# Batched GNN kernel: first batch's loads, norms and splits by halves, the adj product by kind, the last projection in two banks, and new orders for both ends and the body

## Chip, cores and metric

The kernel runs on one core of a Trainium2 chip. The metric is the device time of one launch in microseconds (us): the median of several runs, lower is better.

## What is computed

Sixteen batches of 512 nodes with 256 features. Every node is used here (the mask is all ones, but the kernel reads and applies it).

```python
h = relu(layernorm(x))                       # layer 0
x = x + relu((adj @ h) @ K0)                 # rows of zeros masked
h = relu(layernorm(x))                       # layer 1
q, k, v = per head (8 heads of 64) of h @ W_qkv
attn = softmax(q k^T / 8) * 0.33 + 0.33 * adj + 0.33 * exp(-adj)
x = x + (attn @ v, heads side by side) @ W_out + b_out
```

All shapes: x (16, 512, 256), adj (16, 512, 512), W_qkv (256, 1536), W_out (512, 256), float32.

## The kernel before

**Numbers.** Nearly every product is made of float16 parts: an operand is split into a high part (its float16 cast) and a low part (the rest), and three products are added up in PSUM: high by high, high by low, low by high (the list PRODUCTS). split_mm loops over the tiles and, inside, over the three. So each product needs a cast (h_high, adj_high, p_high, hi_...) and a subtraction (h_low, adj_low, p_low, lo_...) ahead of it. p is the exponential of the scores, by head and half (256 of the 512 keys).

**Engines.** Each engine has its own list of steps in an order written by hand: first() for the front of batch 0, body(b, p) for b = 0 to 14, final(b, p) for b = 15; entries() strings them together. body(b) does the attention of batch b and, between its pieces, the front of batch f = b + 1 (norm, adj product, layer 1 norm, queries, keys, values, first maxima), and the end of batch b - 1. Nothing but semaphores ties the lists together; a step that waits holds up all that stands behind it in its list. SP issues every DMA.

**Front of a batch**, in order of dependence: x and adj arrive; statistics (norm_stats, norm_var on VectorE), the power -1/2 (norm_rstd on GpSimd), norm_bias, relu_norm on ScalarE, h_high, h_low; adj_high, adj_low; adj_h1(f, ft), two groups of 12 matmuls of 512 columns on TensorE; hi_t and lo_t (the result, transposed already); t_kernel, two groups; relu_y; add_y; the same norm for layer 1; h2_transposes, key_mean, hi_h2T, lo_h2T, mask_keys (which needs a mask row that a DMA spreads over the partitions, move_mask_bias); queries_keys and values, 12 groups of six matmuls of 512 columns. Each such group takes one of the two PSUM banks of f_ps in turn, which the pair of hi_... on ScalarE and lo_... on VectorE frees. In batch 0 the weights are split too, and turn_wv and product_wc make the combined weight wc.

**Maxima.** The softmax needs an upper bound per row of scores: maxima_steps makes rough scores from the high parts, take_maxima reduces them on VectorE, maxima_transpose turns the maxima, negate_maxima writes the row m_row, and move_maxima, a DMA of 4 KB, puts it into qb, where it becomes one more row of the score product. scores(b, p, 0, ...) and scores(b, p, 4, ...) wait for it, and for twelve DMAs (move_high, move_low) with move_bias that put queries and keys of four heads into place.

**Attention.** scores(b, p, h, half): four matmuls of 512 columns into one half of s_ps. exponentials on ScalarE, p_high on ScalarE or VectorE, p_low on VectorE (L1295) or GpSimd (L1645). attend(b, p, h, half): 24 matmuls of 65 columns into the bank o_ps. divide on VectorE frees it; pair_transposes, hi_pair_out, lo_pair_out turn two heads into a tile of oT. u_product is the (adj and exp(-adj)) part. projection(b, it), it = 0 to 3, is 18 matmuls of 256 columns into o_ps, two of them side by side; add_projection adds two to x1 and frees the bank; store sends it out.

**Order around the change.** In first(), the front's lists have all of x and adj in one load each; adj_h1(0, 0) waits for both low parts. In final() the projection of batch 15 comes after all the attends. The lists S_ORDER and S_LAST give the order of users of the two halves of s_ps (h for scores, s and f for maxima steps), by which the semaphore counts are worked out.

## Time and profile before

| | |
|---|---|
| time, median of 3 runs | 1188.62 us (1188.56 to 1188.97) |
| profiled execution: its own time | 1187.82 us |
| its span, first to last instruction | 1186.0 us |
| TensorE busy (PE) | 1149.6 us, 97% |
| VectorE (DVE) | 1026.7 us, 87% |
| ScalarE (ACT) | 860.1 us, 73% |
| GpSimd (POOL) | 543.2 us, 46% |

PE is the matmuls, PEld the loading of weights, which runs beside them; SPq is SyncE issuing DMAs. L12 is line 12 of the kernel. Times are us from the start of the span; "[5.45 <-POOL h_s L1622]" is idle time of the engine just before, and what ended it. PEclk is the granted clock of TensorE as a share of full speed.

### The profile page before, as it was taken

What the parts mean: (1) busy time and instruction counts of PE and PEld (TensorE: products, weight loads), DVE (VectorE), ACT (ScalarE), POOL (GpSimd) and SP (SyncE); (2) the same over time, 40 slices, a digit from 0 to 9 for tenths busy, and PEclk for the clock granted to TensorE, in tenths of its full rate; (3) what the DMA queues carried; (4) which work ended last, traced back from release to release, by engine and by line L of the source; (5) the groups of instructions that cost most, each with busy time, mean ns of one, the idle gap of its engine ahead of it and who ended that gap; (6) DMA issues with size and microseconds to landing.
All of it is one profiled execution on the core that took longest, in us unless ns stands there. A gap on an engine that the chain in (4) does not pass through costs nothing.

```text
span 1186.0 us, 28989 instructions
## 1 busy us (share of the span) xinstructions
PE 1149.6 (97%) x11708; PEld 684.8 (58%) x11708; DVE 1026.7 (87%) x1734; ACT 860.1 (73%) x1303; POOL 543.2 (46%) x273
## 2 busy tenths in 40 slices
...
DMA packets 85892, 90.70 MB, mean 76 GB/s; under 512 B 8576, under 2 KB 77312, under 8 KB 85760
## 3 DMA queue, kind: packets, MB, share of 16 engines
...
## 4 chain that ended last, share of the span: by engine, by line
PE 68%; DVE 23%; issue 4%; ACT 3%; POOL 1%; DMA 1%; ACTq 0%; SPq 0%; DVEq 0%
PE f_ps L469 30%; PE o_ps L469 11%; DVE p_s L1295 9%; PE s_ps L571 5%; PE s_ps L593 4%; PE s_ps L595 4%; PE o_ps L614 4%; PE o_ps L618 4%; PE o_ps L616 3%; DVE p_s L1291 2%; ACT p_s L964 2%; PE m_ps L628 2%; DVE stats L1177 2%; DVE hT L1211 1%; POOL rstd L1618 1%
## 5 line engine op out<-in xcount | busy, mean ns | idle before, releaser
L1645 POOL TENSOR_TENSOR p_s<-p_f,p_s 128x1024 f16<-128x1024 f32 x126 | 274.6, 2196 | 453.2 <-DVE p_s L1291 240.4
L1285 DVE TENSOR_REDUCE maxima<-s_ps 128x2 f32<-128x1024 f32 x256 | 304.8, 1218 | 20.9 <-PE s_ps L571 20.9
L955 ACT ACTIVATE p_f<-s_ps 128x1024 f32<-128x1024 f32 x256 | 255.1, 1017 | 14.1 <-PE s_ps L595 14.1
L964 ACT ACTIVATE p_s<-p_f 128x1024 f16<-128x1024 f32 x204 | 208.2, 1050 | 7.9 <-PE o_ps L618 5.0
L614 PE MATMUL o_ps<-vh,p_s 128*128 128x65 f16 x2048 | 200.9, 194 | 0.6 <-DVE o_pair L1314 0.6
L618 PE MATMUL o_ps<-vh,p_s 128*128 128x65 f16 x2048 | 200.9, 193 | 0.0
L616 PE MATMUL o_ps<-vl,p_s 128*128 128x64 f16 x2048 | 200.7, 192 | 0.0
L614 PEld LDWEIGHTS o_ps<-vh,p_s 128*128 128x128 f16 x2048 | 186.7, 98 | 18.2 <-DVE o_pair L1314 1.3
L616 PEld LDWEIGHTS o_ps<-vl,p_s 128*128 128x128 f16 x2048 | 185.6, 98 | 16.8
L593 PE MATMUL s_ps<-qa,ka 128*128 128x512 f16 x512 | 194.3, 379 | 0.7 <-issue 0.6
L595 PE MATMUL s_ps<-qb,km 66*128 66x512 f16 x512 | 194.5, 380 | 0.0
L618 PEld LDWEIGHTS o_ps<-vh,p_s 128*128 128x128 f16 x2048 | 185.5, 97 | 0.0
L469 PE MATMUL f_ps<-hT,wqkv 128*128 128x512 f16 x768 | 181.5, 379 | 1.8 <-DVE slab L1212 0.6
L1295 DVE TENSOR_TENSOR p_s<-p_f,p_s 128x1024 f16<-128x1024 f32 x130 | 154.3, 1218 | 1.5
L879 ACT ACTIVATE slab<-f_ps 128x512 f16<-128x512 f32 x128 | 77.4, 605 | 86.5 <-PE f_ps L469 86.3
L1212 DVE SCALAR_TENSOR_TENSOR slab<-f_ps,slab 128x512 f16<-128x512 f32 x128 | 87.6, 685 | 50.6 <-ACT slab L879 48.8
L469 PEld LDWEIGHTS f_ps<-hT,wqkv 128*128 128x128 f16 x768 | 70.9, 97 | 95.4 <-issue 16.6
L1622 POOL TENSOR_TENSOR h_s<-h_f,h_s 128x1024 f16<-128x1024 f32 x32 | 68.3, 2133 | 92.3 <-ACT h_s L971 87.6
L879 ACT ACTIVATE uT<-f_ps 128x512 f16<-128x512 f32 x32 | 19.1, 596 | 109.9 <-PE o_ps L469 69.9
L469 PE MATMUL f_ps<-adjT,h_s 128*128 128x512 f16 x384 | 90.1, 385 | 5.5 <-POOL h_s L1622 5.5
L469 PE MATMUL o_ps<-wo,oT 128*128 128x256 f16 x768 | 94.5, 273 | 0.5 <-DVE oT L1320 0.5
L469 PE MATMUL f_ps<-wqkv,hT 128*128 128x512 f16 x384 | 91.2, 380 | 0.7 <-DVE slab L1212 0.4
...
## 6 DMA issues: line engine op xcount, KB each, us to landing
adj_sb<-in_adj SPq DMA_DIRECT2D x16, 1024.0 KB, 5.9
qa<-slab SPq DMA_DIRECT2D x128, 128.0 KB
ka<-slab SPq DMA_DIRECT2D x128, 128.0 KB
xin<-in_x SPq DMA_DIRECT2D x16, 512.0 KB, 6.9
...
out<-x SPq DMA_DIRECT2D x15, 512.0 KB, 3.0
...
```

The lines of the kernel that those rows point to most:

```text
L469: last = nc.tensor.matmul(dst, lhs(a, i), rhs(c, i), start=open_group and n == 0, stop=close_group and n == len(steps) - 1)
L593: nc.tensor.matmul(s_ps[:, half, k, :], ka[:, h, cols], qa[:, h, :], start=True, stop=False)
L595: last = nc.tensor.matmul(s_ps[:, half, k, :], km[0:DH + 2, h, cols], qb[0:DH + 2, h, :], start=False, stop=True)
L614: nc.tensor.matmul(dst, hi, vh[:, p, jt, h, 0:DH + 1], start=jt == 0 and it == 0, stop=False, skip_group_check=True)
L616: nc.tensor.matmul(dst[:, 0:DH], hi, vl[:, p, jt, h, :], start=False, stop=False, skip_group_check=True)
L618: last = nc.tensor.matmul(dst, lo, vh[:, p, jt, h, 0:DH + 1], start=False, stop=jt == NT - 1, skip_group_check=True)
L879: nc.scalar.activation(dst, f_ps[:, i % 2, :], ACT.Copy, scale=scale, **more).then_inc(f_hi, 1)
L955: nc.scalar.activation(p_f[:, h % 2, half, :].rearrange("p (k n) -> p k n", k=2), s_ps[:, half], ACT.Exp, scale=DH ** -0.5).then_inc(s_fre ...
L964: nc.scalar.activation(p_s[:, h % 2, half, HI, :], p_f[:, h % 2, half, :], ACT.Copy).then_inc(p_hi[half][h % 2], 1)
L1285: nc.vector.reduce_max(maxima[:, h:h + 2, it], s_ps[:, j % 2], AX_X).then_inc(s_free[j % 2], 1)
L1295: nc.vector.tensor_tensor(p_s[:, h % 2, half, LO, :], p_f[:, h % 2, half, :], p_s[:, h % 2, half, HI, :], ALU.subtract).then_inc(p_lo[half ...
L1645: nc.gpsimd.tensor_tensor(p_s[:, h % 2, half, LO, :], p_f[:, h % 2, half, :], p_s[:, h % 2, half, HI, :], ALU.subtract).then_inc(p_lo[half ...
```

## The change

Five things. (1) Batch 0's x and adj are loaded in halves (load_x0, load_adj0), its norms are made by halves (half_norm_var, half_norm_rstd, half_norm_bias), and its h and adj are split by halves. (2) The adj product is done by kind: adj_product(f, ft, n) does the four tiles of one of the three PRODUCTS, so the high by high part waits for no low part. (3) The last batch's projection is done by project_last(b, half, part), into the two banks of f_ps: part 0 from uT, parts 1 to 4 from one tile of oT each; add_last adds a bank. (4) adj_low moves from GpSimd to VectorE in the body, so does h_low of layer 0, and three more p_low go to GpSimd. (5) first(), body() and final() get new orders on all engines, SP's among them. The diff, cut (new semaphores and small guards are left out; context lines in a moved list are cut too):

```diff
 def load_adj(f):
     wait(sp, adj_sum, NT * f)
-    wait(sp, adj_lo, 2 * f)
+    for half in range(2):
+        sp.wait_ge(adj0_lo[half], 1)
+    wait(sp, adj_lo, 2 * f - 2)
...
+def load_x0(half):
+    ts = slice(2 * half, 2 * half + 2)
+    src = x[0].rearrange("(t p) f -> p t f", p=P)[:, ts, :]
+    sp.dma_start(xin[:, ts, :], src).then_inc(x_half if half == 0 else x_loaded, 16)
...
 def move_mask_bias(f, p):
-    if f == 0:
+    if f < 2:
         sp.wait_ge(bias_stored, 16)
...
 def first():
-    load_x(0)
-    load_adj(0)
-    load_k0()
+    load_x0(0)
+    load_x0(1)
+    load_adj0(0)
     load_ident()
     load_mask_rows()
+    load_adj0(1)
+    load_qkv()
     load_out()
-    load_qkv()
-    load_b()
+    load_k0()
+    load_x(1)
     store_mask_bias()
     move_mask_bias(0, 0)
-    move_bias(0, 1)
+    move_mask_bias(1, 1)
     move_bias(0, 0)
+    move_high(0, 0)
+    load_b()
     load_adj(1)
-    load_x(1)
-    move_high(0, 0)
-    move_mask_bias(1, 1)
     move_low(0, 0)
     move_maxima(0, 0, 0)
+    move_bias(0, 1)
     move_high(0, 1)
     move_low(0, 1)
...
     before, load = after_first(b), has_load(b)
     if before:
         store(b - 1, 1 - p)
+    move_bias(b + 1, 0)
     move_maxima(b, p, 1)
-    if load:
-        load_adj(b + 2)
-    move_bias(b + 1, 0)
     move_high(b + 1, 0)
+    move_low(b + 1, 0)
     if load:
         load_x(b + 2)
-    move_low(b + 1, 0)
+        move_mask_bias(b + 2, p)
+        load_adj(b + 2)
+    move_maxima(b + 1, 1 - p, 0)
     move_bias(b + 1, 1)
-    move_maxima(b + 1, 1 - p, 0)
-    if load:
-        move_mask_bias(b + 2, p)
     move_high(b + 1, 1)
     move_low(b + 1, 1)
...
+def adj_product(f, ft, n):
+    a, c = PRODUCTS[n]
+    if f and ft == 0:
+        if n == 0:
+            pe.wait_ge(h_hi, 2 * f + 1)
+            pe.wait_ge(adj_hi, 2 * f)
+        elif n == 1:
+            pe.wait_ge(adj_lo, 2 * f)
+        else:
+            pe.wait_ge(h_lo, 2 * f + 1)
+    bank = f_bank(f, F_T + ft) if n == 0 else f_ps[:, (F_T + ft) % 2, :]
+    for i in range(NT):
+        if f == 0 and i % 2 == 0:
+            if n == 0:
+                pe.wait_ge(*((h0_hi, 1) if i == 0 else (h_hi, 1)))
+                pe.wait_ge(adj0_hi[i // 2], 1)
+            elif n == 1:
+                pe.wait_ge(adj0_lo[i // 2], 1)
+            else:
+                pe.wait_ge(*((h0_lo, 1) if i == 0 else (h_lo, 1)))
+        last = nc.tensor.matmul(bank, h_s[:, a, i, ft * P:(ft + 1) * P], adjT[:, c, i, :],
+                                start=n == 0 and i == 0, stop=n == 2 and i == NT - 1)
+    if n == 2:
+        last.then_inc(f_full, 1)
 def adj_h1(f, ft):
-    if ft == 0:
-        pe.wait_ge(adj_lo, 2 * (f + 1))
-        pe.wait_ge(h_lo, 2 * f + 1)
-    bank = f_bank(f, F_T + ft)
-    split_mm(bank, lambda a, i: h_s[:, a, i, ft * P:(ft + 1) * P],
-             lambda c, i: adjT[:, c, i, :], NT).then_inc(f_full, 1)
+    for n in range(len(PRODUCTS)):
+        adj_product(f, ft, n)
...
+def project_last(b, half, part):
+    dst = f_ps[:, half, :].rearrange("p (k n) -> p k n", k=2)
+    if part == 0:
+        both_evacuated(b, F_U + 1)
+        pe.wait_ge(f_free[half], f_count(b, F_U + half))
+    else:
+        pe.wait_ge(m_free, m_pair(b, part - 1) + 1)
+    for k in range(2):
+        rows = slice((2 * half + k) * P, (2 * half + k + 1) * P)
+        tiles = range(KT) if part == 0 else (part - 1,)
+        for i in tiles:
+            for n, (a, c) in enumerate(PRODUCTS):
+                lhs = uT[:, a, i, rows] if part == 0 else oT[:, a, i, rows]
+                rhs = wc[:, c, i, :] if part == 0 else wo[:, c, i, :]
+                last = nc.tensor.matmul(dst[:, k, :], lhs, rhs,
+                                        start=part == 0 and k == 0 and i == 0 and n == 0,
+                                        stop=part == PAIRS and n == len(PRODUCTS) - 1,
+                                        skip_group_check=True)
+    if part == PAIRS:
+        last.then_inc(o_full, 1)
...
 def first():
     turn_mask()
-    adj_h1(0, 0)
-    adj_h1(0, 1)
     sum_nodes()
+    sum_batches()
+    adj_product(0, 1, 0)
+    adj_product(0, 0, 0)
+    adj_product(0, 0, 1)
+    adj_product(0, 1, 1)
+    adj_product(0, 0, 2)
+    adj_product(0, 1, 2)
+    t_kernel(0, 0)
+    t_kernel(0, 1)
     turn_wv()
-    t_kernel(0, 0)
-    sum_batches()
...
+    maxima_steps(0, 0, 0, 0)
...
-    maxima_steps(0, 0, 0, 0)
...
+    maxima_steps(0, 0, 0, 1)
...
-    maxima_steps(0, 0, 0, 1)
...
+    queries_keys(0, 3, Q)
...
-    queries_keys(0, 3, Q)
...
 def final(b, p):
...
+    attend(b - 1, q, HEADS - 1, 1)
...
-    attend(b - 1, q, HEADS - 1, 1)
+    pair_transposes(b - 1, PAIRS - 1)
+    maxima_steps(b, p, 1, 0)
+    u_product(b, 0)
...
-    pair_transposes(b - 1, PAIRS - 1)
-    u_product(b, 0)
-    maxima_steps(b, p, 1, 0)
...
+    u_product(b, 1)
+    maxima_steps(b, p, 1, 2)
...
-    maxima_steps(b, p, 1, 2)
+    scores(b, p, 2, 0)
+    scores(b, p, 2, 1)
...
-    scores(b, p, 2, 0)
-    scores(b, p, 2, 1)
-    maxima_transpose(b, 1)
+    scores(b, p, 3, 0)
...
-    scores(b, p, 3, 0)
+    maxima_transpose(b, 1)
...
+    scores(b, p, 5, 0)
...
-    scores(b, p, 5, 0)
...
+    scores(b, p, 7, 0)
     attend(b, p, 4, 1)
     pair_transposes(b, 1)
-    scores(b, p, 7, 0)
+    project_last(b, 0, 0)
     scores(b, p, 7, 1)
+    project_last(b, 0, 1)
     attend(b, p, 5, 0)
     attend(b, p, 5, 1)
-    u_product(b, 1)
+    project_last(b, 1, 0)
     attend(b, p, 6, 0)
     attend(b, p, 6, 1)
     pair_transposes(b, 2)
+    project_last(b, 1, 1)
+    project_last(b, 1, 2)
     attend(b, p, 7, 0)
     attend(b, p, 7, 1)
+    project_last(b, 0, 2)
     pair_transposes(b, PAIRS - 1)
-    projection(b, 0)
-    projection(b, 1)
-    projection(b, 2)
-    projection(b, 3)
+    project_last(b, 0, 3)
+    project_last(b, 1, 3)
+    project_last(b, 0, 4)
+    project_last(b, 1, 4)
...
+def adj0_high(half):
+    act.wait_ge(adj_half if half == 0 else adj_loaded, 16)
+    jts = slice(2 * half, 2 * half + 2)
+    nc.scalar.activation(adjT[:, HI, jts, :], adj_sb[:, jts, :], ACT.Copy).then_inc(adj0_hi[half], 1)
...
 def first():
-    adj_high(0, 0)
-    adj_high(0, 1)
+    adj0_high(0)
...
+    adj0_high(1)
...
+    adj_exponential(0, 0)
+    adj_exponential(0, 1)
...
-    adj_exponential(0, 0)
-    high_qkv(K)
...
+    adj_exponential(0, 2)
...
-    copy_wvT()
-    high_qkv(V)
-    adj_exponential(0, 1)
+    adj_exponential(0, 3)
+    high_qkv(K)
...
+    copy_wvT()
...
-    adj_exponential(0, 2)
+    high_qkv(V)
...
-    adj_exponential(0, 3)
...
-    mean_scaled(0)
-    g_high(0, 0)
...
-    high_wc()
...
+    g_high(0, 0)
+    g_high(0, 1)
...
-    g_high(0, 1)
...
+    high_wc()
+    mean_scaled(0)
...
 def body(b, p):
     f, q = b + 1, 1 - p
     before = after_first(b)
     adj_high(f, 0)
-    adj_exponential(f, 0)
     if before:
         hi_pair_out(b - 1, PAIRS - 1)
     exponentials(b, 0, 0)
     exponentials(b, 0, 1)
+    adj_exponential(f, 0)
+    adj_high(f, 1)
+    relu_norm(f, q, 0, 0)
+    adj_exponential(f, 1)
+    p_high(b, 0, 1)
     p_high(b, 0, 0)
-    adj_exponential(f, 1)
-    relu_norm(f, q, 0, 0)
-    p_high(b, 0, 1)
-    adj_high(f, 1)
+    relu_norm(f, q, 0, 1)
     hi_u(b, 0)
-    adj_exponential(f, 2)
-    relu_norm(f, q, 0, 1)
     h_high(f, 0)
     exponentials(b, 1, 0)
     exponentials(b, 1, 1)
+    p_high(b, 1, 0)
+    adj_exponential(f, 2)
     hi_u(b, 1)
...
+    negate_maxima(b, 1)
...
 def _(dve):
 def norm_stats(f, p, layer, half):
     if layer == 0:
-        dve.wait_ge(x_loaded, 16 * (f + 1))
+        if f == 0 and half == 0:
+            dve.wait_ge(x_half, 16)
...
+def half_norm_var(layer, half):
+    dve.wait_ge(ln_stats, 2 * layer + half + 1)
+    ts = slice(2 * half, 2 * half + 2)
+    for t in (2 * half, 2 * half + 1):
+        last = nc.vector.bn_aggr(meanvar[:, t, :], stats[:, t, :])
+    last.then_inc(half_aggr, 1)
+    dve.wait_ge(half_aggr, 2 * layer + half + 1)
+    last = nc.vector.tensor_scalar(var_eps[:, ts], meanvar[:, ts, 1], EPS, None, ALU.add)
+    last.then_inc(half_var if half == 0 else ln_var, 1)
...
+def adj0_low(half):
+    dve.wait_ge(adj0_hi[half], 1)
+    jts = slice(2 * half, 2 * half + 2)
+    nc.vector.tensor_tensor(adjT[:, LO, jts, :], adj_sb[:, jts, :], adjT[:, HI, jts, :],
+                            ALU.subtract).then_inc(adj0_lo[half], 1)
...
+def h0_high(half):
+    dve.wait_ge(ln_relu, 2 * half + 2)
+    ts = slice(2 * half, 2 * half + 2)
+    nc.vector.tensor_copy(h_s[:, HI, ts, :], h_f[:, ts, :]).then_inc(h0_hi if half == 0 else h_hi, 1)
...
+def add_last(b, p, half):
+    dve.wait_ge(o_full, O_USES * b + HEADS + half + 1)
+    dve.wait_ge(b_added, b + 1)
+    rows = slice(2 * half, 2 * half + 2)
+    nc.vector.scalar_tensor_tensor(x1[:, p, rows, :], f_ps[:, half, :].rearrange("p (t n) -> p t n", t=2),
+                                   1 / W_SCALE, x1[:, p, rows, :], ALU.mult, ALU.add).then_inc(o_free, 1)
...
 def first():
     constants()
     norm_stats(0, 0, 0, 0)
+    half_norm_var(0, 0)
     norm_stats(0, 0, 0, 1)
-    norm_var(0, 0)
-    norm_bias(0, 0)
+    half_norm_bias(0, 0)
     cast_mask()
-    adj_low(0, 0)
-    adj_low(0, 1)
-    h_high(0, 0)
+    half_norm_var(0, 1)
     spread_mask()
-    low_qkv(Q)
+    half_norm_bias(0, 1)
+    h0_high(0)
+    sum_mask()
+    adj0_low(1)
+    h0_high(1)
+    h0_low(0)
+    adj0_low(0)
+    adj_parts(0, 0)
+    adj_parts(0, 1)
+    count_nodes()
+    any_nodes()
+    h0_low(1)
     low_kernel()
+    bias_mask()
     scale_wo()
     lo_t(0, 0)
+    rows_used(0)
     lo_t(0, 1)
-    sum_mask()
-    count_nodes()
-    rows_used(0)
     high_wo()
-    adj_parts(0, 0)
+    adj_parts(0, 2)
+    low_qkv(Q)
     add_y(0, 0, 0)
     norm_stats(0, 0, 1, 0)
     add_y(0, 0, 1)
...
 def body(b, p):
...
+    adj_low(f, 0)
+    if before:
...
+    take_maxima(b, 1, 0)
...
-    norm_var(f, 0)
-    take_maxima(b, 1, 0)
-    norm_bias(f, 0)
-    adj_parts(f, 0)
-    adj_parts(f, 1)
...
+    norm_var(f, 0)
...
+    norm_bias(f, 0)
...
+    p_low(b, 0, 1)
+    take_maxima(b, 1, 4)
+    take_maxima(b, 1, 5)
+    lo_u(b, 0)
...
-    take_maxima(b, 1, 4)
-    take_maxima(b, 1, 5)
-    p_low(b, 0, 0)
-    lo_u(b, 0)
-    rows_used(f)
+    mask_u(b, 1)
+    h_low(f, 0)
+    adj_low(f, 1)
...
-    mask_u(b, 1)
...
+    adj_parts(f, 0)
+    rows_used(f)
...
-    p_low(b, 1, 0)
-    p_low(b, 1, 1)
-    p_high(b, 2, 1)
+    p_low(b, 2, 1)
...
-    p_low(b, 2, 1)
...
-    p_low(b, 2, 0)
+    adj_parts(f, 1)
+    adj_parts(f, 2)
...
+def half_norm_rstd(layer, half):
+    pool.wait_ge(half_var if half == 0 else ln_var, layer + 1)
+    ts = slice(2 * half, 2 * half + 2)
+    nc.gpsimd.tensor_tensor(rstd[:, ts], var_eps[:, ts], minus_half[:, ts],
+                            ALU.pow).then_inc(half_rstd if half == 0 else ln_rstd, 1)
...
 def first():
...
-    norm_rstd(0, 0)
-    h_low(0, 0)
-    norm_rstd(0, 1)
+    half_norm_rstd(0, 0)
+    half_norm_rstd(0, 1)
+    half_norm_rstd(1, 0)
+    half_norm_rstd(1, 1)
...
+    h_low(0, 1)
+    g_low(0, 1)
...
-    g_low(0, 1)
...
 def body(b, p):
     f, q = b + 1, 1 - p
-    adj_low(f, 0)
     norm_rstd(f, 0)
-    p_low(b, 0, 1)
-    adj_low(f, 1)
-    h_low(f, 0)
+    p_low(b, 0, 0)
+    p_low(b, 1, 0)
+    p_low(b, 1, 1)
+    p_low(b, 2, 0)
     p_low(b, 3, 1)
     norm_rstd(f, 1)
     p_low(b, 5, 0)
     p_low(b, 5, 1)
+    add_b(f, q)
     p_low(b, 6, 0)
+    p_low(b, 7, 1)
+    p_low(b, 6, 1)
+    p_low(b, 7, 0)
+    g_low(f, 0)
+    g_low(f, 1)
     h_low(f, 1)
...
-def final(b, p):
-    p_low(b, 0, 1)
-    p_low(b, 0, 0)
-    p_low(b, 1, 1)
-    p_low(b, 1, 0)
-    p_low(b, 5, 0)
-    p_low(b, 7, 1)
```

## Rows read from the trace of the kernel before

**Rows 1.** Busy time of each engine, mean clock and DMA share in stretches of the span.
```profile
core 0: us, PE busy (x) PEld busy (x) DVE busy (x) ACT busy (x) POOL busy (x), PEclk, DMA share, GB/s
0.00:14.95 14.95, 0.33 (x1) 0.21 (x2) 7.78 (x21) 6.75 (x14) 5.14 (x7) 1.00 0.76 277
...
26.85:31.89 5.04, 0.00 (x1) 0.01 (x1) 3.57 (x16) 4.05 (x8) 1.01 (x1) 0.74 0.00 0
...
60.11:74.78 14.67, 11.04 (x46) 3.96 (x45) 13.77 (x24) 10.95 (x19) 8.95 (x5) 0.88 0.47 109
74.78:1126.25 1051.47, 1047.57 (x10807) 624.85 (x10806) 927.87 (x1562) 792.34 (x1196) 505.37 (x251) 1.00 0.31 75
...
1169.20:1182.80 13.60, 10.63 (x124) 8.71 (x124) 4.49 (x10) 1.79 (x3) 0.61 (x1) 1.00 0.06 20
...
210.10:281.35 71.25, 71.00 (x732) 42.34 (x732) 63.05 (x107) 53.56 (x81) 34.23 (x18) 1.00 0.33 77
```

**Rows 2.** All of TensorE's waits from 133 to 1126 us: total, times, longest.
```profile
PE s_ps L593 <- issue: 0.6, 1, 0.6
PE m_ps L526 <- DVE h_s L1204: 0.2, 1, 0.2
```

**Rows 3.** Front in order of time, VectorE and GpSimd: start, length, what, idle before.
```profile
4.79 1.41 DVE L1177 BATCH_NORM_STATS2 stats<-xin 128x6 f32<-128x256 f32 x4 [1.41 <-DMA xin<-in_x]
...
6.97 1.03 POOL L1618 TENSOR_TENSOR rstd<-var_eps,minus_half 128x4 f32<-128x4 f32 x1 [4.45 <-DVE var_eps L1187]
...
12.69 2.12 POOL L1622 TENSOR_TENSOR h_s<-h_f,h_s 128x1024 f16<-128x1024 f32 x1 [4.69 <-DVE h_s L1204]
```

**Rows 4.** Front in order of time, TensorE.
```profile
14.95 7.34 PE L469 MATMUL f_ps<-adjT,h_s 128*128 128x512 f16 x24 [5.45 <-POOL h_s L1622]
...
31.89 2.17 PE L511 MATMUL f_ps<-ident,h_f 128*128 128x128 f32 x8 [5.04 <-ACT h_f L871]
...
38.74 2.75 PE L469 MATMUL f_ps<-hT,wqkv 128*128 128x512 f16 x12
```

**Rows 5.** DMA issues of the first 16 us: size each, us from issue to landing.
```profile
adj_sb<-in_adj SPq DMA_DIRECT2D x1, 1024.0 KB, 6.3
xin<-in_x SPq DMA_DIRECT2D x1, 512.0 KB, 4.0
```

**Rows 6.** Groups of instructions of one pass, 204.3 to 275.55 us: count, busy us, mean ns.
```profile
L1645 POOL TENSOR_TENSOR p_s<-p_f,p_s 128x1024 f16<-128x1024 f32 x8 | 17.4, 2192 | 28.3 <-DVE p_s L1291 14.4 <-ACT p_s L964 13.9
...
L1295 DVE TENSOR_TENSOR p_s<-p_f,p_s 128x1024 f16<-128x1024 f32 x8 | 9.5, 1217 | 0.1
```

**Rows 7.** DMA issues of the whole execution, from the page.
```profile
adj_sb<-in_adj SPq DMA_DIRECT2D x16, 1024.0 KB, 5.9
...
qb<-m_row SPq DMA_DIRECT2D x32, 4.0 KB, 1.7
```

**Rows 8.** Last batch in order of time, GpSimd, VectorE and TensorE.
```profile
1145.21 2.14 POOL L1645 TENSOR_TENSOR p_s<-p_f,p_s 128x1024 f16<-128x1024 f32 x1 [7.88 <-DVE p_s L1291]
...
1145.65 2.26 DVE L1262 COPY_PREDICATED f_ps<-mask_all,mean_col 128x512 f32<-128x512 uint16 x1
...
1170.47 0.69 DVE L1262 COPY_PREDICATED f_ps<-mask_all,mean_col 128x512 f32<-128x512 uint16 x1
...
1181.26 1.47 PE L469 MATMUL o_ps<-wo,oT 128*128 128x256 f16 x12
```

**Rows 9.** TensorE's waits from 1166 us to the end.
```profile
PE m_ps L628 <- DVE o_pair L1314: 0.9, 1, 0.9
PE o_ps L469 <- DVE x L1328: 0.8, 1, 0.8
PE o_ps L614 <- DVE o_pair L1314: 0.6, 1, 0.6
PE o_ps L469 <- DVE oT L1320: 0.5, 1, 0.5
```

**Rows 10.** End of a pass in order of time: the maxima's DMA, the next scores.
```profile
268.62 0.56 SPq L377 DMA_DIRECT2D qb<-m_row  x1
...
271.00 0.38 PE L593 MATMUL s_ps<-qa,ka 128*128 128x512 f16 x1
```

More of the change, by code:

```diff
@@ L1090, in body @@
                 relu_y(f, 1)
-                exponentials(b, 4, 1)
                 hi_pair_out(b, 0)
                 exponentials(b, 4, 0)
+                exponentials(b, 4, 1)
+                adj_exponential(f, 3)
                 p_high(b, 4, 0)
```

203 lines of the change are left out of this document (112 added, 91 removed).

## Prediction

> **What bounds the kernel now.** I read the stretches first, then TensorE's waits, then the two ends in order of time. From 74.78 to 1126.25 us TensorE is busy for 1047.57 of 1051.47 us at full clock [rows 1], and in all of 133 to 1126 us only two waits of it are recorded, 0.8 us together [rows 2]. One pass is 71.25 us with TensorE busy for 71.00 [rows 1]. So the fourteen full passes of the loop body are bound by TensorE's own work. An edit there can lose time and hardly win any. What is idle lies elsewhere: about 14.6 us before the first product, 5.04 us without a matmul at 26.85 and a clock of 0.74 on average there, 3.6 us (and a clock of 0.88) in the start of the first body from 60.11 to 74.78, and 3.0 us among the last matmuls [rows 1]. The profiled execution took 1187.82 us with a span of 1186.0; the median of the runs is 1188.62, 0.8 above it, and I add that at the end.
>
> **The front.** Before, the first product waits for h_low, the GpSimd subtraction that starts at 12.69 [rows 3]; that waits for the whole chain of x, norm, relu, with ScalarE splitting all of adj ahead of relu. The product starts at 14.95 and its 24 matmuls take 7.34 us, where twelve at full clock take 2.75 (the first queries, at 38.74) [rows 4]: 1.9 us go to the lower of the two clock levels after the idle start, nine or so matmuls at twice their time.
>
> Now x comes in halves. The whole x landed 4.0 us after an issue at 0.73 [rows 5]; the first half I put at 3.8. Statistics of a half are 0.7 (half of 1.41), aggregate, epsilon 0.4, so GpSimd's power starts at 5.2. On four columns it took 1.03 [rows 3]; two columns have no row: between 0.5 and 1.0, and I take 1.0. Bias at 6.4. The first half of adj (third in the queue instead of all of it second) is there at about 5.7, so ScalarE splits it to 6.7, relu of half 0 to 7.9, second adj half (adj landed 6.3 after 1.23, and the same bytes stand before it) to 8.9, relu of half 1 to 10.1. VectorE has h0_high(0) at 9.0, sum_mask at 9.75, adj0_low(1) to 10.9 (1.22 each as L1295 [rows 6]), h0_high(1) 11.25, h0_low(0) and adj0_low(0) to 13.1, two adj_parts, count_nodes and any_nodes to 15.6, h0_low(1) to 16.2.
>
> On TensorE sum_batches, now ahead of the products, waits for sum_mask, so the first product starts at 10.1. The eight matmuls high by high and the next eight run while VectorE still makes low parts; the same nine are slow again, 1.9 us. The last of each low group wait for h0_low(1), 16.2. End 17.8 against 22.3: 4.5 us won, where the start alone is 4.9 earlier. The first products before the low parts is what adj_product by kind buys.
>
> Next: hi_t (0.6), lo_t (0.69), then two t_kernel groups from 19.4, which keep their length of 1.4 each: last matmul 22.1 instead of 26.85. Then turn_wv (1.07) stands there rather than ahead of them. Layer 1's norms are by halves too, so the chain of add_y, statistics, power (1.01) and bias runs for half 0 while the second half of y is made (relu_y 22.3 to 23.1, add_y 24.0, statistics of half 0 in between, power 24.6 to 25.6 and 25.7 to 26.7): relu of half 0 starts at 25.8, of half 1 at 27.0, the first transposes at 26.4 against 31.89 [rows 4], 5.5 won. TensorE is idle 3.2 us there. In the old gap of 5.04 the clock fell (0.74); I assume it does here too and give nothing for it. product_wc then starts at 29.2 and ends at 33.5, against 38.74 [rows 4] for the first queries: 5.2 won. Under it lies mask_keys, which needs bias_moved. That transfer is now behind load_x(1), which itself waits for both add_y (24.0): mask bias stored by 28, mask there at about 31.3, mask_keys 31.4 to 32.6. If x(1)'s 512 KB took 1 us more, it would start to show.
>
> From the first queries to the first scores: 21.37 us before. The matmuls are 18.2 (eight groups of queries and keys and four of values, 12 x 6 x 0.216 = 15.6; four maxima steps 2.4; a transpose 0.2), and each group waits for its bank, which lo_pair or lo_values frees one group later: 2.5 us of that, 3.2 before. So 20.7. But maxima_transpose(0, 0) now has one queries_keys group behind it (1.4 us) instead of two, and the row of maxima still needs 0.25 on ScalarE and 1.7 from issue to landing [rows 7]; that puts a new wait of about 1.3 us before scores(0, 0). First scores at 55.6 instead of 60.11: **4.5 us** won. Bounds 3 and 6.
>
> **The start of the first body.** 14.67 us with 11.04 busy [rows 1]: maxima_steps wait for the exponentials, then for take_maxima, and the clock of 0.88 takes at most 14.67 x 0.12 = 1.8. ScalarE's adj_exponential is moved behind the exponentials (0.7 sooner), VectorE gets adj_low ahead of the statistics (under the scores). I get 2.9 idle instead of 3.6; the clock may or may not fall again. Between 0.7 and 0.7 + 1.8 = 2.5; the stall of up to 1.5 us that let the clock fall gets shorter, so I take **1.9 us**, nearer to the upper end.
>
> **The body.** Counts are unchanged: GpSimd has 8 p_low and VectorE 8 now [rows 6]; after, 11 and 5, and VectorE has both adj_low and h_low(f, 0) instead. Both engines, and ScalarE with 13 p_high, keep their sums. What matters is lateness. By walking a body's queues with these durations, adj_low(f, 1) is done about 0.8 us before the second kind of product asks for it, mask_keys about 0.1 us late for queries_keys, adj_low(f, 0) fits between divide and lo_pair_out if adj is there. On SP's queue move_maxima(b, 1) now stands behind move_bias(b+1, 0), which waits for scores(b, 3): 0.65 and 1.7 [rows 7] after them the row is there, and t_kernel and pair_transposes cover 3.3; 0.9 left. I put 0.5 us over all bodies as loss, bounds -2 and +14 (rival A).
>
> One thing speaks against more GpSimd work. COPY_PREDICATED of the same shape took 2.26 us when it met a GpSimd subtraction that ran from 1145.21 to 1147.35, and 0.69 us alone [rows 8]. So a VectorE operation that meets one of the three more p_low can cost up to 1.6 us on VectorE, and nothing where it doesn't wait. In my walk adj_parts(f, 0) meets p_low(b, 1, 1); it would end at most 1.6 us later, divide(b, 0) with it, and attend(b, 1, 0) asks for that divide about 0.9 us after even this: hidden. If that cover were gone, 0.7 us a body. The Trainium skill (SBUF — State Buffer, Who interferes with whom) has it as a lock on a shared pair of ports, taken for the whole instruction, also by VectorE operations with two SBUF inputs; by that rule adj_parts pays the whole 1.6, and the trace agrees for the one form shown.
>
> **The end.** Before, four waits, 0.9, 0.8, 0.6 and 0.5 us, and some tenths in switching, about 3.7 us in all [rows 9]. add_projection must free the one bank between projections 1 and 2 (0.8): gone, since the halves now lie in two banks. Of the 72 matmuls of the last projection, 42 (12 in 1.47 us [rows 8], 0.112 each, 4.7 us) move ahead of the last attend, as work that had to be done, and fill the divide before pair_transposes(2). After attend(7, 1): six matmuls (0.67) under divide(7) (about 1.05), 0.4 wait; transposes 0.6; twelve matmuls (1.35) under hi_pair_out and lo_pair_out (1.5), 0.2 wait; twelve matmuls. So 0.6 instead of 3.7. What follows the last matmul (one addition, the store: 1182.8 to 1186) is the same. Against it stands maxima_transpose, which is nearer to scores(4, 0) (2.4 us of matmuls cover a chain of 2.3; 0 to 0.5), and step 0 of the maxima that waits 0.4 for an exponential. **2.8 us** won net, bounds 1.5 and 3.5.
>
> **Sum.** -4.5 - 1.9 + 0.5 - 2.8 = -8.7, against the profiled execution's own time: 1187.8 - 8.7 = 1179.1, with 0.8 for the median about 1180.
>
> **Rivals.**
> A, slower or nothing: a wait at the top of each body. load_adj(b+2), 1 MB, was issued at the head of SP's list and is now behind move_low and load_x; it is issued some 4.8 us before move_maxima(b+1, 0) (268.62), whose row scores(0, 0) needs at 271.00 [rows 10]. In the first loads, 1.5 MB of x and adj needed 6.8 us from issue 0.73 to landing [rows 5]. In my walk load_x is issued at 262.7 (twelve moves of 0.65 after hi_pair(f, 1, K) at 254.9); that gives 269.5, with the mask's 128 KB 269.9. adj's median landing is 5.9 after its issue [rows 7]; from 263.9 that is 269.8, and up to 1.2 more with x ahead of it. A small transfer queued behind it may land as late. The Trainium skill (DMA: Bandwidth & Descriptors, Queues, rings and completion order) says that descriptors of one ring are consumed in ring order, so the small transfer can't overtake; no row here shows the two together. If adj lands after 271, scores wait for the row, and adj_high, adj_low, lo_pair_out and projection(b-1, 0) slip with it. Without any loss in the body the gain is 9.2, so it decides when the wait is over 9.2 / 14 = 0.66 us a body. At 1 us, +14 - 9.2 = +4.8: 1193.4. Chance 0.13 of no gain or a loss. With 0.3 us a body, 4.2 - 9.2: 1183.6 (0.15).
> B, the front doesn't give: the mask or the halves come late, or the clock stays down longer because TensorE now works in more and shorter pieces. Each such slow start costs 1.9. Gain of the front 1 to 2, total -5: 1183.5. Chance 0.15.
> C, more: the clock does not fall in the shorter gap or in the first body (about 1 and 1), and the body loses nothing: 1177. Chance 0.12.
> My forecast, 1177.5 to 1182.5: 0.45.
>
> **Range.** 1176 to 1188 takes in the bounds of the ends (-4.5 to -9.5 and -1.5 to -3.5 give 1176 to 1183), B and the milder part of A; it leaves out A's worse part (0.12) and C's far side (0.05). The likeliest case has 1177.5 to 1182.5. Within 0.2% is 1186.2 to 1191.0, about what a measurement of this kernel can tell from no change: 0.08, of it 0.05 from A and 0.03 from B's tail. Slower 0.1, the rest of A and mishaps of its kind. Faster 0.82.
>
> **What would show it.** First adj product near 10, end near 18; transposes of h near 26; first queries near 33.5, first scores near 55.6 with a wait on the row of maxima; passes of the body still 71.25 us long; in the last 14 us two waits under 0.5 in place of four. Wrong if a pass takes 71.6 or more, with TensorE's wait at scores(0, 0) or lo_pair_out; or if the first product starts after 12.

## Result: 3.6% slower, nearly all of it in the body

| | before | after |
|---|---|---|
| median of the runs | 1188.59 us (1187.78 to 1188.97) | 1230.98 us (1227.01 to 1234.81) |
| ratio, 95% interval | | 1.0357 (1.0338 to 1.0376) |
| profiled execution, own time; span | 1187.82; 1186.0 | 1234.06; 1232.3 |

To see where it went I cut both executions at key_mean, eight small matmuls that come once per batch, and at the last matmul:

| stretch | before | after | difference |
|---|---|---|---|
| start to key_mean of batch 0 | 34.09 | 28.16 | -5.93 |
| first pass | 67.15 | 71.43 | +4.28 |
| fourteen full passes | 998.41 (71.25 to 71.74 each) | 1048.80 (72.50 to 77.20) | +50.39 |
| last key_mean to last matmul | 83.08 | 80.47 | -2.61 |
| last matmul to end | 3.30 | 3.40 | +0.10 |

So the end is shorter, as planned. The front is shorter too, but most of what it wins is given back in the first pass. And each full pass is 3.6 us longer. The first row of the table is one execution of each kernel: the runs below whose front is that of the change reach the first key_mean at 28.60 to 30.58 us, and e4, with the front of before, at 35.42.

Stretches of the changed kernel, columns as in [rows 1]: the time to the first adj product, the gap before the transposes, the start of the first body, and one full pass.

```profile
core 0: us, PE busy (x) PEld busy (x) DVE busy (x) ACT busy (x) POOL busy (x), PEclk, DMA share, GB/s
0.00:10.08 10.08, 0.87 (x4) 0.57 (x5) 6.34 (x25) 4.73 (x8) 3.41 (x7) 1.00 0.80 266
21.98:25.96 3.98, 0.88 (x9) 0.64 (x7) 3.15 (x13) 3.14 (x7) 1.37 (x2) 1.00 0.15 41
56.63:72.77 16.14, 13.78 (x45) 4.50 (x46) 11.41 (x19) 9.15 (x16) 3.14 (x2) 0.68 0.39 89
...
180.07:254.73 74.66, 71.84 (x730) 43.22 (x729) 62.16 (x107) 53.31 (x82) 34.86 (x18) 0.98 0.28 74
```

The pass that took 71.25 us with 71.00 busy takes 74.66 with 71.84 busy, at a mean clock of 0.98. TensorE's waits from 133 to 1166 us, which were two short ones before [rows 2]:

```profile
PE s_ps L636 <- issue: 30.1, 13, 3.2
PE f_ps L491 <- DVE hT L1381: 7.4, 14, 0.8
```

L636 is the first product of scores. It waits in each pass, 1.3 to 3.2 us and 2.3 in the mean; the second wait, 0.53 us a pass, is queries_keys(f, 0, Q) waiting for mask_keys. One pass in order of time, SyncE's issues and the first scores (start, length):

```profile
193.24 1.77 SPq L330 DMA_DIRECT2D xin<-in_x  x1
195.11 0.45 SPq L357 DMA_DIRECT2D mask_all<-mask_bias_rows  x1
195.73 0.37 SPq L338 DMA_DIRECT2D adj_sb<-in_adj  x1
199.37 0.57 SPq L399 DMA_DIRECT2D qb<-m_row  x1
...
204.21 0.38 PE L636 MATMUL s_ps<-qa,ka 128*128 128x512 f16 x1 [2.29 <-issue]
```

The row of maxima is issued at 199.37 and needed at 201.9. It lands 4.8 us after its issue and the scores start with it. Before, it took 1.7 [rows 7]. TensorE around that wait:

```profile
201.90:204.25 2.35, 0.06 (x2) 0.07 (x2) 0.76 (x3) 0.38 (x1) 0.00 (x0) 1.00 0.85 245
204.25:210.00 5.75, 5.75 (x30) 3.65 (x30) 2.57 (x4) 4.15 (x6) 0.00 (x0) 0.70 0.72 166
210.00:216.00 6.00, 6.00 (x42) 3.22 (x41) 4.57 (x12) 1.27 (x4) 1.02 (x1) 1.00 0.20 48
```

After 2.35 us nearly without work it runs 5.75 us at a mean clock of 0.70, so part of it at the lower level: at most 5.75 x 0.30 = 1.7 us lost on top in this pass. Over the whole pass the busy time is 71.84 against 70.69 in a pass without the wait (e1 below), 1.15 more, and that is what I count. 2.3 + 1.15 is 3.45 of the 3.6 us. The clock falls so in eleven of the fourteen full passes. In the other three, after waits of 1.3, 2.0 and 2.0 us, it stays up; in the first of them:

```profile
352.98:358.98 6.00, 6.00 (x45) 3.99 (x46) 3.84 (x6) 4.79 (x6) 0.00 (x0) 1.00 0.85 198
```

So the length of the wait alone doesn't tell whether the clock falls; what does is not shown. The DMA issues of the changed kernel, size each and median to landing:

```profile
adj_sb<-in_adj SPq DMA_DIRECT2D x15, 1024.0 KB, 8.0
xin<-in_x SPq DMA_DIRECT2D x15, 512.0 KB, 4.2
mask_all<-mask_bias_rows SPq DMA_DIRECT2D x16, 128.0 KB, 5.9
```

adj takes 8.0 where it took 5.9 [rows 7].

The front, TensorE in order of time, beside [rows 4]:

```profile
10.08 1.03 PE L526 MATMUL f_ps<-adjT,h_s 128*128 128x512 f16 x2
11.48 6.26 PE L526 MATMUL f_ps<-adjT,h_s 128*128 128x512 f16 x22 [0.37 <-DVE h_s L1334]
19.20 2.78 PE L491 MATMUL f_ps<-wk,hT 128*128 128x256 f16 x24 [1.46 <-DVE hT L1322]
25.96 2.17 PE L554 MATMUL f_ps<-ident,h_f 128*128 128x128 f32 x8 [3.10 <-ACT h_f L949]
```

First queries follow at 33.13 (38.74 before), first scores at 56.63 (60.11), after 2.8 us without a matmul; from there the same fault as in the body shows once more. SyncE's issues of adj and the row of maxima in the front, the landing times of these two, and TensorE after it:

```profile
46.58 0.39 SPq L338 DMA_DIRECT2D adj_sb<-in_adj  x1
...
52.55 0.57 SPq L399 DMA_DIRECT2D qb<-m_row  x1
```
```profile
adj_sb<-in_adj SPq DMA_DIRECT2D x1, 1024.0 KB, 7.5
qb<-m_row SPq DMA_DIRECT2D x1, 4.0 KB, 4.0
```
```profile
53.84:56.63 2.79, 0.00 (x0) 0.03 (x1) 2.35 (x4) 1.54 (x2) 0.00 (x0) 1.00 0.63 140
56.63:60.44 3.81, 3.30 (x12) 0.92 (x13) 1.63 (x4) 2.64 (x4) 0.00 (x0) 0.70 0.87 200
60.44:65.43 4.99, 4.99 (x16) 1.73 (x16) 2.79 (x10) 3.05 (x8) 1.02 (x1) 0.55 0.57 131
...
68.61:72.77 4.16, 4.16 (x15) 1.59 (x14) 4.16 (x4) 0.60 (x1) 0.71 (x1) 0.62 0.00 0
```

The clock loss there is at most 3.81 x 0.30 + 4.99 x 0.45 + 4.16 x 0.38 = 5.0 us, against at most 1.8 before [rows 1]. In the last 27 us TensorE has one wait left, where it had four in the last 20 us before [rows 9]:

```profile
PE m_ps L671 <- DVE o_pair L1442: 0.3, 1, 0.3
```

### The profile page after: what moved, and what is told of

Its sections match the earlier page's. It is cut to its first block, busy times and chain, and to the rows that moved or that the text cites. A ratio compares the mean times of both kernels' runs of the same rounds, so it can differ in the third digit from the quotient of the medians.

```text
span 1232.3 us, 29016 instructions
## 1 busy us (share of the span) xinstructions
PE 1166.3 (95%) x11708; PEld 698.3 (57%) x11708; DVE 1024.5 (83%) x1742; ACT 863.0 (70%) x1304; POOL 552.4 (45%) x272
## 4 chain that ended last, share of the span: by engine, by line
PE 74%; DVE 18%; issue 5%; POOL 1%; DMA 1%; ACT 1%; SPq 0%; DVEq 0%; ACTq 0%
PE f_ps L491 27%; PE o_ps L491 10%; PE f_ps L526 7%; PE s_ps L636 5%; PE s_ps L614 5%; PE s_ps L638 5%; DVE p_s L1423 4%; PE o_ps L657 3%; PE o_ps L661 3%; PE o_ps L659 3%; PE m_ps L671 2%; DVE stats L1265 2%; DVE e_sb L1353 2%; DVE hT L1322 2%; DVE hT L1381 2%
## 5 line engine op out<-in xcount | busy, mean ns | idle before, releaser
L1790 POOL TENSOR_TENSOR p_s<-p_f,p_s 128x1024 f16<-128x1024 f32 x169 | 380.6, 2264 | 442.2 <-ACT p_s L1048 232.8
L636 PE MATMUL s_ps<-qa,ka 128*128 128x512 f16 x512 | 201.6, 394 | 35.4 <-issue 32.6
L1048 ACT ACTIVATE p_s<-p_f 128x1024 f16<-128x1024 f32 x205 | 211.2, 1051 | 30.6 <-PE o_ps L661 27.8
L657 PE MATMUL o_ps<-vh,p_s 128*128 128x65 f16 x2048 | 204.2, 194 | 0.1
L661 PE MATMUL o_ps<-vh,p_s 128*128 128x65 f16 x2048 | 204.0, 194 | 0.0
L659 PE MATMUL o_ps<-vl,p_s 128*128 128x64 f16 x2048 | 203.9, 192 | 0.0
L638 PE MATMUL s_ps<-qb,km 66*128 66x512 f16 x512 | 202.6, 396 | 0.0
L1423 DVE TENSOR_TENSOR p_s<-p_f,p_s 128x1024 f16<-128x1024 f32 x87 | 106.4, 1223 | 15.3 <-ACT p_s L1048 15.3
L1763 POOL TENSOR_TENSOR rstd<-var_eps,minus_half 128x4 f32<-128x4 f32 x30 | 30.4, 1012 | 187.2 <-DVE var_eps L1275 187.2
L636 PEld LDWEIGHTS s_ps<-qa,ka 128*128 128x128 f16 x512 | 51.7, 101 | 84.2 <-issue 38.5
L491 PE MATMUL f_ps<-gT,h_s 128*128 128x512 f16 x384 | 92.1, 391 | 0.0
```

Of the source, the lines that this page charges most:

```text
L491: last = nc.tensor.matmul(dst, lhs(a, i), rhs(c, i), start=open_group and n == 0, stop=close_group and n == len(steps) - 1)
L636: nc.tensor.matmul(s_ps[:, half, k, :], ka[:, h, cols], qa[:, h, :], start=True, stop=False)
L638: last = nc.tensor.matmul(s_ps[:, half, k, :], km[0:DH + 2, h, cols], qb[0:DH + 2, h, :], start=False, stop=True)
L657: nc.tensor.matmul(dst, hi, vh[:, p, jt, h, 0:DH + 1], start=jt == 0 and it == 0, stop=False, skip_group_check=True)
L659: nc.tensor.matmul(dst[:, 0:DH], hi, vl[:, p, jt, h, :], start=False, stop=False, skip_group_check=True)
L661: last = nc.tensor.matmul(dst, lo, vh[:, p, jt, h, 0:DH + 1], start=False, stop=jt == NT - 1, skip_group_check=True)
```

## Experiments

Theory at the start: the transfers that SyncE's new body list puts ahead of the row of maxima make it late. Rival: the new lists of the compute engines are late.

**e1: SyncE's body list of before, all else as changed.**

```diff
 def body(b, p):
     ...
-    move_bias(b + 1, 0)
     move_maxima(b, p, 1)
+    if load:
+        load_adj(b + 2)
+    move_bias(b + 1, 0)
     move_high(b + 1, 0)
-    move_low(b + 1, 0)
     if load:
         load_x(b + 2)
-        move_mask_bias(b + 2, p)
-        load_adj(b + 2)
-    move_maxima(b + 1, 1 - p, 0)
+    move_low(b + 1, 0)
     move_bias(b + 1, 1)
+    move_maxima(b + 1, 1 - p, 0)
+    if load:
+        move_mask_bias(b + 2, p)
```

> Theory 1 (a queue of transfers): SyncE's new body list issues load_adj just ahead of the row of maxima, the row lands with or behind adj, and scores(b+1, 0, 0) waits 2.3 us a pass; the clock that falls after it costs the rest of the 3.6 us. With SyncE's body list of the kernel before, and nothing else changed, that wait is gone: passes of 71.3 to 71.8 us, 1180 to 1186 us. Theory 2 (the engines): the wait comes from the new lists of VectorE, GpSimd or ScalarE, and SyncE's list doesn't matter: passes stay near 74.8 us, 1225 to 1235 us.

Measured: 1182.46 us, 0.9949 of before (0.9933 to 0.9966). Passes 71.28 us. Theory holds, the rival is out. TensorE's waits from 133 to 1124 us, and one pass:

```profile
PE f_ps L493 <- DVE hT L1383: 7.7, 14, 0.8
PE s_ps L638 <- issue: 0.6, 2, 0.4
```
```profile
242.50:313.78 71.28, 70.69 (x732) 42.53 (x731) 62.47 (x107) 53.49 (x82) 35.28 (x17) 1.00 0.30 77
```

TensorE's new body order is 0.3 us shorter (70.69 busy against 71.00), and the wait for mask_keys eats that up.

**e2: only load_adj(b + 2) moved, from behind the mask row to ahead of move_high(b + 1, 0).**

> Only load_adj(b+2) is issued earlier, ahead of move_high(b+1, 0); load_x(b+2) and the mask row stay where the change put them. If adj's 1 MB is what holds the row of maxima up: 1180 to 1188 us. If load_x and the mask row, issued some 5 us ahead of the row, hold it up too: a wait of 0.5 to 1.5 us a pass is left, 1190 to 1205 us. By theory 2: 1225 to 1235 us.

1184.87 us, 0.9966 (0.9955 to 0.9978), passes 71.28. x and the mask ahead of the row do it no harm once adj is gone from there.

**e3: the body lists of all five engines as before, the ends and the product by kind as changed** (adj_low goes back to GpSimd with it).

> The body lists of all five engines are those of the kernel before; the front, the last batch and the product by kind stay as changed. Both theories: the passes are 71.25 us again, and what is left is what the two ends give. If they give what the prediction said (4.5 + 2.8, and part of 1.9): 1180 to 1182 us. If the front gives 1 to 2 us only: 1184 to 1186 us. The product by kind alone would show as passes over 71.3 us.

1183.22 us, 0.9954 (0.9939 to 0.9969). Passes 71.25, so the product by kind costs nothing in the body. The two ends give 5.0 us (2.6 of it in the last batch), less than the 7.3 expected: the first scores still wait, 3.5 us, and the clock still falls.

**e4: the kernel before with SyncE's new body list alone.**

> The kernel before with SyncE's body list of the change alone. Theory 1: this alone costs most of the loss, 2.5 to 3.6 us a pass, 1222 to 1240 us. Theory 2: 1187 to 1192 us.

1212.84 us, 1.0210 (1.0195 to 1.0226). SyncE's list alone costs 24.6 us, with this wait (whole execution):

```profile
PE s_ps L591 <- issue: 20.4, 12, 3.5
```

Less than expected: only 12 passes wait, 1.7 us in the mean, and the clock falls in three of them where it fell in eleven of fourteen. The scores ask for the row at the same time, 8.68 us after load_x's issue in the median (8.67 in the changed kernel), but here the row lands at 10.10 and there at 10.74. Why it lands sooner is not shown.

**e5: e1, and load_adj(1) and load_b moved ahead of move_high(0, 0) in the front.**

```diff
     move_bias(0, 0)
+    load_adj(1)
+    load_b()
     move_high(0, 0)
-    load_b()
-    load_adj(1)
```

> The kernel of e1, and in the front load_adj(1) and load_b are issued ahead of move_high(0, 0) instead of behind it. Theory: the front has the same fault as the body: 1 MB issued at 46.6 us, ahead of six small moves and the row of maxima, so the row landed 4.0 us after its issue and the first scores waited 2.8 us, after which the clock fell for two products (about 3 us more). Then the wait shrinks to 1 us or less, and the second key_mean comes 2 to 5 us sooner: 1178 to 1181 us against 1182.5 for e1. Rival: the wait and the slow clock come from the end of the front's chain itself (rough scores, transpose, row), not from adj: 1182 to 1183 us.

1178.96 us, 0.9921 (0.9908 to 0.9935). The row lands 1.7 us after issue, the first scores come at 55.16 after 0.5 us of waiting, and the clock doesn't fall:

```profile
55.16:67.15 11.99, 9.48 (x45) 3.51 (x45) 11.49 (x20) 9.83 (x18) 2.44 (x2) 1.00 0.58 134
```

**e6: e1, and on VectorE adj_parts(f, 2) moved from ahead of add_y to behind mask_keys.**

> The kernel of e1, and VectorE's adj_parts(f, 2), 0.7 us, stands behind mask_keys instead of 9 us ahead of it. Theory: in e1 VectorE runs without a pause from 231 us on into mask_keys and is 0.5 us late for queries_keys(f, 0, Q) in every pass, and TensorE's shorter body list (70.69 us busy against 71.00) hides that. With 0.7 us taken out of this run of VectorE the wait goes and a pass takes 70.8 us: 1175 to 1177 us. Rival: the chain that is late starts elsewhere (ScalarE's exponentials ahead of hi_h2T, or the power on GpSimd), and moving 0.7 us on VectorE changes little: 1181 to 1183 us.

1200.36 us, 1.0097 (1.0084 to 1.0111): wrong, and instructive. TensorE's waits from 133 to 1120 us, and VectorE and GpSimd in one pass. The last two lines are of e1: adj_parts(f, 1) and (f, 2) where no GpSimd work meets them, and adj_parts(f, 3), alone behind mask_keys:

```profile
PE f_ps L493 <- DVE slab L1325: 13.2, 13, 1.0
PE f_ps L493 <- DVE hT L1383: 7.5, 14, 0.5
```
```profile
246.09 3.28 DVE L1355 SCALAR_TENSOR_TENSOR e_sb<-adj_sb,par_all,e_sb 128x512 f32<-128x512 f32 x2
```
```profile
246.25 2.57 POOL L1792 TENSOR_TENSOR p_s<-p_f,p_s 128x1024 f16<-128x1024 f32 x1 [7.65 <-DVE p_s L1421]
```
```profile
229.79 1.40 DVE L1355 SCALAR_TENSOR_TENSOR e_sb<-adj_sb,par_all,e_sb 128x512 f32<-128x512 f32 x2
...
245.22 0.75 DVE L1355 SCALAR_TENSOR_TENSOR e_sb<-adj_sb,par_all,e_sb 128x512 f32<-128x512 f32 x1
```

Two adj_parts that meet p_low on GpSimd take 3.28 us instead of 1.40, and lo_pair behind them is late by 1.0 us a pass. In e1 the one adj_parts there starts 0.17 us ahead of p_low (245.39) and takes 0.75, so it isn't held up; in e6 a second one stands behind it and meets p_low under way. The wait for mask_keys is still there: VectorE only stood idle for 0.62 us at add_y, waiting for relu_y. The work taken away didn't lie in the chain. The Trainium skill (SBUF — State Buffer, Who interferes with whom) says that a VectorE instruction with two SBUF inputs contends with a GpSimd instruction that reads SBUF, over ports that the two share and that are locked; the rows agree.

**e7: e5 and e6 together.**

> e5 and e6 together. The two lie in different parts of the run, so their gains add up: 1170 to 1175 us, if each gives what its theory says.

1196.54 us, 1.0071 (1.0059 to 1.0084): e6's loss less e5's gain, 3.8 us less than e6.

**e8: the changed kernel; the row of maxima (heads 0 to 3, body) issued by ScalarE behind negate_maxima, in its own queue; adj_high(f, 0) behind the first exponentials, adj_low(f, 0) behind norm_stats.**

The edit, cut (the issue's two waits and the two moved steps are left out):

```diff
 # SyncE, body
-    move_maxima(b + 1, 1 - p, 0)
 # ScalarE, body
     negate_maxima(f, 0)
+    act.dma_start(row, m_row[:, :]).then_inc(max_moved, 16)
     hi_pair(f, 3, K)
```

> The changed kernel as it is, with load_adj late on SyncE, but the row of maxima of heads 0 to 3 in the body is issued by ScalarE, in a queue of its own, right behind negate_maxima. Besides, adj_high(f, 0) stands behind the first two exponentials and adj_low(f, 0) behind norm_stats, so that neither holds up the batch while adj is still on its way. Theory (order in the queue): the row overtakes adj, the wait at scores(b, 0, 0) is gone, passes of 71.3 to 72.5 us, 1183 to 1200 us. Rival (shared bandwidth: 1 MB in flight slows every transfer): the row lands late in its own queue too, passes stay over 73.5 us, 1212 us or more.

1233.62 us, 1.0393 (1.0374 to 1.0412). The row is as late in a queue of its own, so my theory of the order in one queue falls:

```profile
qb<-m_row ACTq DMA_DIRECT2D x13, 4.0 KB, 4.6
```

**e13: e8 with SyncE's body list of before,** to read ScalarE's queue without the loads.

> e8 with SyncE's body list of the kernel before: the row of maxima is issued by ScalarE in its own queue as in e8, and adj and x are landed by then. e8's row took 4.6 us in that queue, as much as in SyncE's, but nothing shows what it takes there without a load behind which it could wait. If that queue is as fast as SyncE's (1.7 us), e8's 4.6 us are the load's doing and not the queue's, the wait at scores(b, 0, 0) is gone, 1182 to 1190 us. If ScalarE's queue is slow by itself: 3 us or more to landing, a wait of 1 us or more a pass, over 1200 us, and e8 says nothing on overtaking.

1188.98 us, 1.0007 (0.9995 to 1.0018), no wait for the row:

```profile
qb<-m_row ACTq DMA_DIRECT2D x13, 4.0 KB, 1.7
```

So that queue is as fast as the other, and the 4.6 us are the loads' doing whichever queue the row is in. In all 13 passes of e8 the row lands behind adj, by 0.29 us in the median. The Trainium skill (DMA: Bandwidth & Descriptors, Queues, rings and completion order) says that each DMA engine takes turns between the queues that it has work for, a whole packet of several descriptors at a time. Had such turns let the row pass, e8 would have come to the 1183 to 1200 us of its expectation; the trace shows no passing.

**e9: the changed kernel, mask row issued behind the row of maxima.**

```diff
     if load:
         load_x(b + 2)
-        move_mask_bias(b + 2, p)
         load_adj(b + 2)
     move_maxima(b + 1, 1 - p, 0)
+    if load:
+        move_mask_bias(b + 2, p)
```

> The changed kernel as it is, with one move: in the body the mask row's transfer (128 KB over all partitions) is issued behind the row of maxima instead of ahead of load_adj. In the profile of the changed kernel the mask's last packets land 2.7 us after x's, and adj's 1 MB 2.8 us after the mask's: by theory (what matters is the work that lies ahead in the 16 DMA engines, in time and not in bytes) the mask is half of the backlog, adj and the row land about 2.5 us sooner and the wait of 2.3 us at scores(b, 0, 0) is gone or under 0.5: passes of 71.3 to 72.5 us, 1185 to 1198 us. Rival (adj's 1 MB right ahead of the row is the whole of it): 128 KB of 1.66 MB less, the wait shrinks by a tenth, 1222 us or more.

1183.43 us, 0.9954 (0.9939 to 0.9969). That one move of 128 KB gives back 47.5 us, with load_adj still behind load_x. adj's landing time, 8.0 us in the changed kernel, from 133 to 1120 us:

```profile
adj_sb<-in_adj SPq DMA_DIRECT2D x13, 1024.0 KB, 6.3
```

**e12: the mask row behind load_adj, still ahead of the row of maxima.**

> The changed kernel with two transfers of the body swapped: load_x, load_adj, mask row, row of maxima (the mask stood ahead of load_adj). In the changed kernel the row of maxima lands 10.7 us after load_x's issue, with the mask behind the row 8.2 us. Theory (all work issued ahead of the row counts, wherever it stands): the mask is still ahead of the row, which lands 10 to 11 us after load_x's issue; passes of 74 to 75 us, 1220 to 1232 us. Rival (the mask hurts because it splits x from adj and delays adj's issue and start; behind adj it costs the row little): adj lands 7 us after load_x's issue, the row by 9; 1183 to 1200 us.

1188.27 us, 0.9997 (0.9988 to 1.0007). Theory wrong, rival right: the mask costs the row little there (0.5 us in the table below), and the whole kernel 4.8 us against e9.

**e11: the changed kernel's order, but that transfer reads 128 different rows of x instead of one row 128 times.** It leaves out the node mask from batch 2 on.

> The changed kernel with its order of transfers, mask row ahead of load_adj. Only the source of that transfer differs in the body: 128 packets of 1 KB from 128 different rows of x in place of 128 reads of one row of 1 KB. This leaves out the node mask from batch 2 on (the bytes are x's), so its time alone counts. Theory (the repeated reading of one row is what is slow, 128 KB then hold up what is behind them for 2.5 us): the transfer takes under 0.5 us of the engines, adj and the row of maxima land some 2 us sooner, 1184 to 1195 us. Rival (any 128 KB at that place, or the place itself, does it): 1222 to 1235 us.

1206.44 us, 1.0142 (1.0119 to 1.0164): between the two. Medians over the 13 passes from 133 to 1120 us, each worked out pass by pass from the issue and landing times, in us after load_x's issue:

| | issue of adj | adj landed | issue of the row | row landed | time |
|---|---|---|---|---|---|
| after (x, mask, adj, row) | 1.38 | 10.20 | 6.12 | 10.74 | 1230.98 |
| e8 (same, row in ScalarE's queue) | 1.38 | 9.48 | 5.98 | 10.52 | 1233.62 |
| e11 (same, 128 rows) | 1.38 | 8.92 | 6.12 | 9.47 | 1206.44 |
| e12 (x, adj, mask, row) | 0.77 | 7.36 | 6.12 | 8.68 | 1188.27 |
| e9 (x, adj, row, mask) | 0.77 | 7.23 | 6.11 | 8.20 | 1183.43 |

Between x and adj the mask makes adj 3.0 us later (10.20 against 7.23) and the row 2.5 (10.74 against 8.20). In each run the row lands behind adj in every pass, by 0.2 to 0.5 us in the median. 0.6 of adj's delay is the mask's issue on SyncE (1.38 against 0.77). The rest shows in the flow: the DMA engines of the changed kernel in the middle of x, in the mask's stretch, and in the middle of adj (last two columns: share, GB/s):

```profile
196.50:197.50 1.00, 1.00 (x6) 0.49 (x5) 1.00 (x2) 0.55 (x1) 1.00 (x2) 1.00 0.92 324
198.00:199.50 1.50, 1.50 (x29) 1.03 (x28) 1.42 (x5) 0.86 (x2) 1.50 (x1) 1.00 0.69 115
200.50:201.50 1.00, 1.00 (x40) 1.00 (x37) 0.36 (x1) 0.60 (x1) 1.00 (x1) 1.00 1.03 398
```

In the median the mask lands 2.5 us behind x there, and 0.3 us behind it when it reads 128 different rows (e11). The last 128 packets of 1 KB before its landing took 48 to 210 ns each in the mean of a pass, and 46 to 73 in e11. So the repeated reading of one row costs time at that place; going by e11's time it is about half of the loss. Behind adj (e12) it hardly does: these packets take 46 to 48 ns, and the mask lands 0.3 us behind adj. What makes the difference is not shown, nor why the mask is as late in the pass with 48 ns. In e11 the DMA engines are busy for only two thirds of these 2 us of one pass, in which x ends and adj begins:

```profile
195.00:197.00 2.00, 2.00 (x31) 1.19 (x28) 1.92 (x6) 0.86 (x2) 2.00 (x2) 1.00 0.67 245
```

Why a small transfer between two large ones leaves them idle stays open.

**e10: e5, and on VectorE norm_var(f, 1) ahead of lo_pair_out(b, 0).** The chain that ends in mask_keys runs over norm_var, and lo_pair_out stood in it for nothing.

> The kernel of e5, and on VectorE norm_var(f, 1) stands ahead of lo_pair_out(b, 0) instead of behind it. Theory: the chain that ends in mask_keys and is 0.5 us late for queries_keys(f, 0, Q) in each pass runs over relu_y, add_y, statistics, norm_var, the power on GpSimd (1.0 us, with VectorE idle for 0.38 of it) and norm_bias; lo_pair_out's 0.7 us stands in it for nothing. With the two swapped the idle 0.38 us goes, the wait shrinks to about 0.15 us, a pass takes 70.9 us: 1172.5 to 1175.5 us. Rival: ScalarE, whose exponential and four relu follow each other there, is what is late: no change, 1178 to 1180 us.

1175.35 us, 0.9892 (0.9876 to 0.9909): the fastest version, 1.1% faster than before. Passes 71.05 us, and the wait for mask_keys shorter by 0.26 us a pass (8.0 in e5 to 4.4, over 14):

```profile
PE f_ps L493 <- DVE hT L1383: 4.4, 14, 0.5
```

## Why the prediction was wrong

**The step that failed** is the body's term of the sum, "0.5 us over all bodies": the fourteen full passes lost 50.4 us. What sized it so is in rival A, "that gives 269.5, with the mask's 128 KB 269.9": the mask was put at 0.4 us, by its bytes. It measured 3.0 us at adj's landing and 2.5 at the row's (table above). Without it the walk was near: 6.8 us from load_x's issue to adj's landing predicted (262.7 to 269.5), 7.2 measured in e9, and the kernel then takes 1183.4 us. With it adj lands at 262.7 + 10.2 = 272.9 in the prediction's times and the row at 262.7 + 10.7 = 273.4, where scores need it at 271.0: a wait of 2.4, measured 2.3. Without the mask the row comes at 262.7 + 8.2 = 270.9, just in time. So A's mechanism was named and where it begins was right; its size wasn't, and it got 0.28 instead of most of the chance. A line of the page of before could have warned of it:

```profile
mask_all<-mask_bias_rows SPq DMA_DIRECT2D x16, 128.0 KB, 3.1
```

The mask's own landing took 3.1 us for 128 KB where the row of maxima took 1.7 for 4 KB [rows 7], and I went by bytes.

**A's price per us of wait** was 14 us over the 14 passes ("At 1 us, +14 - 9.2 = +4.8"). The wait is 2.3 us, but a pass is 3.6 longer, for the most part because the clock falls after it. The prediction had the clock in the ends and not in the rival.

**The body otherwise.** With SyncE's list of before "0.5 us over all bodies" would hold: e1 has passes of 71.28 against 71.25. It comes from two sizes that cancel, though: mask_keys is 0.53 us late (I said 0.1) and TensorE's list is 0.3 shorter (I had nothing). More GpSimd work does no visible harm there; e6 shows the price when the cover is gone.

**The front** was right up to the first queries: 10.08 (10.1), products end 17.74 (17.8), transposes 25.96 (26.4), first queries 33.13 (33.5), in the profiled execution; the other runs with this front have the first queries at 33.58 to 36.53. The clock didn't fall in the gap before the transposes (1.00 in 21.98:25.96), where I had assumed that it would. The "new wait of about 1.3 us" before the first scores was 2.8, since load_adj(1) stands ahead of the moves and of the row: first scores at 56.63, not 55.6, 3.5 us won and not 4.5. I had followed that load for the body and not for the front. Without it the wait is 0.5 us (e5), less than my 1.3.

**The start of the first body**: "1.9 us" won; 1.5 lost (16.14 against 14.67), after that wait and with the clock down. With adj out of the way (e5) the first scores are at 55.16 and the stretch takes 11.99: 2.7 won, a little over the bound of 2.5, as the clock stays up. Then the two terms give 7.6 where I had 6.4.

**The end**: "2.8 us" won, 2.6 measured, by the named means: one wait of 0.3 where I had 0.4 and 0.2.

**Together**, -3.5 for the front, +1.5 for the start, +50.4 for the passes and -2.6 for the end make +45.8 where the sum had -8.7; the two profiled executions differ by 46.2. With both loads placed well (e5) the change takes 1178.96 us, near the 1180 of the sum, but by other terms: the front and the start give 7.6 instead of 6.4, and the body's two misses cancel.
